# Deformable-convolution stage: hats ahead of the taps, transposes and interpolation in turn tap by tap

## The chip, the cores and the metric

One Trainium2 chip, one core. The metric is the device time of one launch in microseconds (us). Engines are named as in the profile: PE is TensorE (PEld its weight loads), DVE VectorE, ACT ScalarE, POOL GpSimd, SP the engine that issues most DMAs.

## The reference

The input is `x`, 8 images of 64 channels and 16 x 16 pixels. One launch computes a chain of blocks:

```python
# 1. group norm, then a 3x3 deformable convolution (64 -> 64) with offsets and masks from a 3x3 convolution:
v = corner(y0, x0) * (1 - wy) * (1 - wx) + corner(y0, x0 + 1) * (1 - wy) * wx \
    + corner(y0 + 1, x0) * wy * (1 - wx) + corner(y0 + 1, x0 + 1) * wy * wx    # for each pixel and tap
out = einsum('bgckhw,ogck->bohw', v * mask, w) + b                             # 9 taps, added to x
# 2. a 3x3 convolution with gates (sigmoid) and a 4x4 matrix normalised 20 times by rows and columns
# 3. causal attention, 8 heads; 4. a top-2 mixture of 8 experts (GELU, 256 wide)
# 5. a windowed attention sum;  6. a top-2 mixture of 16 experts (SiLU, 128 wide)
```

The change touches block 1 alone. Bilinear sampling there is written as products of "hats": the weight of input pixel (a, b) for the sampling point (sy, sx) is relu(1 - |sy - a|) * relu(1 - |sx - b|), times the mask.

## The kernel before, in words

Every engine has its own program, written out by hand; semaphores connect them, and each engine runs its program in order. Two images share the 128 partitions (64 channels each, `h` 0 and 1), so there are J = 4 pairs of images, 9 taps, and 36 tap steps `i`.

Block 1 goes like this.

- The offsets come out of a convolution (L1324, L1331). DVE adds biases (L838, L843).
- **U.** For each of 16 tiles of 128 pixels, PE multiplies the normalised input by the weights of all nine taps (L1351, six float32r matmuls, 576 columns in two PSUM banks). Three pairs of banks are used in turn, so tile n waits until tile n - 3 has been copied. `U_ACT` and `U_DVE` (L151, L152) say which engine copies which tile out of PSUM into `U`: ACT copies 0, 1, 2, 4, 6, 8 to 12 and 14 (L634), DVE copies 3, 5, 7, 13 and 15 (L854).
- **Hats.** For each pair of images `j`, DVE takes the difference of coordinate and grid (`hat_diff`, L857), ACT takes Abs (L642) and Relu(1 - x) (L645) in place, and DVE multiplies half of it with the mask (L876). Pair 0 is done among the U copies; pair j + 1 during the taps of pair j: its difference behind the first unit of products, its Abs and Relu behind taps 2 and 5.
- **Products.** A unit is three taps (`TRIPLE`); for each of 12 units DVE writes four products of 128 x 768 (L887) into `prods`, two buffers in turn. A unit waits until the transposes of the unit two before it are done.
- **Taps.** For a tap step PE transposes the products, eight 128 x 128 transposes into two PSUM banks out of six (L1379); ACT copies each bank into a slot of `ST` (L662), `ST_TAPS` = 6 slots of one tap; then PE interpolates (`interpolate`, L1363): four float32 matmuls of 64 output columns each, those of `h` 0 and 1 on the two column halves of the array, adding up nine taps in PSUM. PE first waits for all U copies (L1366, L1367). It works by units: three taps of transposes, then the interpolation of the three taps before them, so interpolation lags by three to six taps.
- **End of a pair.** DVE adds input and bias (`x1_image`, L867) once the nine taps are done, behind the second unit of products of the next pair, and takes statistics (L769). After the last pair a group norm follows, whose square root ACT takes (L602), and the second block begins.

## Time and profile before

| | us |
|---|---|
| median of 3 runs | 523.97 (523.0 to 524.02) |
| the profiled execution | 523.0 |
| its span, first to last instruction | 521.2 |
| PE busy | 464.2 (89%) |
| DVE busy | 361.1 (69%) |
| ACT busy | 266.6 (51%) |
| POOL busy | 170.7 (33%) |
| mean granted clock of PE | 0.965 |

The profiled execution is 1.8 us longer than its span, for what lies around the first and the last instruction. Busy shares are means over the whole span. A row of the profile gives line, engine, operation, output and inputs, and the number of instructions. Times in the rows count from the start of the span. Ends of matmuls are modelled, so the distance from one start to the next says more than a duration.

### The profile page before, as it was taken

The page shows a single profiled execution, that of the slowest core. Times are in us where ns is not written, and L with a number is a line of the kernel's source. Part 1 is how long each engine was busy: PE and PEld are TensorE (multiplying, and loading weights), DVE is VectorE, ACT ScalarE, POOL GpSimd, SP SyncE. Part 2 cuts the span into 40 slices and gives each one's busy share as a digit, 9 for nine tenths or more (in the row PEclk, how much of TensorE's full clock was granted, in tenths as well). Part 3 has the DMA queues.
Part 4 walks back from the last instruction along what each step waited for, and adds up shares of the span by engine and source line. Part 5 has one row for each costly group of instructions (what it writes and reads, how often), then busy time and mean ns, then how long its engine had stood idle before and what let it go on. Part 6 is the DMA issues. An engine that isn't in the chain of part 4 may idle for free.

```text
span 521.2 us, 9463 instructions
## 1 busy us (share of the span) xinstructions
PE 464.2 (89%) x3372; PEld 403.1 (77%) x3372; DVE 361.1 (69%) x1050; ACT 266.6 (51%) x631; POOL 170.7 (33%) x217
## 2 busy tenths in 40 slices
PE   0998999959239999999999999999999989989994
PEld 0687777734228898899999899999999878878893
DVE  3288778358866768978787634266477898787844
ACT  2468666521308897888897544444443223322230
POOL 4800000001312584572233324133263435434332
PEclk9999999979758999999999999999999999999997
DMA  8200000000120303000000000000000000000000
GB/s 201 95 2 1 2 1 1 0 1 1 33 48 3 80 3 82 1 3 1 2 2 1 2 0 2 1 1 0 3 1 0 1 3 0 1 14 8 2 11 10
DMA packets 5458, 8.14 MB, mean 16 GB/s; under 512 B 2850, under 2 KB 4514, under 8 KB 4900
## 3 DMA queue, kind: packets, MB, share of 16 engines
q1 hardware_dynamic: 5268, 7.43, 5.8%
q8 instruction: 27, 0.44, 0.4%
q10 hardware_dynamic: 144, 0.11, 0.1%
q14 instruction: 19, 0.16, 0.1%
HBM read 7.01 MB, written 0.52 MB: 14 GB/s over the span
## 4 chain that ended last, share of the span: by engine, by line
PE 69%; DVE 20%; ACT 4%; issue 4%; DMA 1%; POOL 0%; SPq 0%; DVEq 0%; ACTq 0%; POOLq 0%
PE PS L1651 10%; PE PS L1619 10%; PE PS L1636 9%; PE PS L1363 6%; PE PS L1600 6%; PE PS L1379 6%; PE PS L1524 4%; PE PS L1536 3%; PE PS L1324 2%; DVE M L934 2%; PE PS L1465 2%; PE PS L1553 2%; PE PS L1552 2%; ACT score_arena L721 2%; PE PS L1469 2%
## 5 line engine op out<-in xcount | busy, mean ns | idle before, releaser
L513 POOL TENSOR_TENSOR pr<-pr 128x512 f32<-128x512 f32 (+2 forms) x70 | 67.2, 960 | 108.6 <-DVE pr L1032 37.1
L753 ACT ACTIVATE VV<-PS 128x512 f32<-128x512 f32 x64 | 38.2, 597 | 86.8 <-PE PS L1651 86.8
L1619 PEld LDWEIGHTS PS<-wk,hid 128*128 128x128 f32 x512 | 66.6, 191 | 6.4 <-ACT hid L743 1.2
L1636 PEld LDWEIGHTS PS<-wk,hid 128*128 128x128 f32 x512 | 67.0, 191 | 5.7
L743 ACT ACTIVATE hid<-PS,wk 128x512 f32<-128x512 f32 x64 | 43.8, 687 | 49.2 <-PE PS L1600 49.2
L1619 PE MATMUL PS<-wk,hid 128*128 128x64 f32 x512 | 63.9, 268 | 0.7 <-ACT hid L743 0.7
L1636 PE MATMUL PS<-wk,hid 128*128 128x64 f32 x512 | 64.1, 268 | 0.0
L721 ACT ACTIVATE score_arena<-score_arena,nmx 128x128 f32<-128x128 f32 (+1 forms) x128 | 56.9, 447 | 13.7 <-DVE nmx L1127 13.2
L1258 DVE TENSOR_TENSOR hid<-VV,PS 128x512 f32<-128x512 f32 x64 | 43.8, 686 | 23.2 <-PE PS L1651 16.6
L1651 PE MATMUL PS<-YTs,WH 128*128 128x512 f32 x128 | 57.6, 450 | 1.8 <-DVE hid L1258 1.8
L1651 PE MATMUL PS<-YTs,WL 128*128 128x512 f32 x128 | 50.6, 395 | 0.0
L662 ACT ACTIVATE st_mem<-PS 128x512 f32<-128x512 f32 x72 | 36.5, 614 | 21.6 <-PE PS L1379 21.6
L887 DVE TENSOR_TENSOR prod<-hats 128x768 f32<-128x768 f32 x48 | 42.5, 951 | 0.1
L1524 PE MATMUL PS<-YTs,QH 128*128 128x128 f32 (+1 forms) x128 | 38.3, 323 | 0.0
L1536 PE MATMUL PS<-cst,score_arena 128*128 128x128 f32 x192 | 33.0, 280 | 4.4 <-ACT score_arena L721 3.9
L1379 PEld LDWEIGHTS PS<-cst,prod 128*128 128x128 f32 x288 | 31.3, 141 | 7.1 <-issue 3.5
L1379 PE MATMUL PS<-cst,prod 128*128 128x128 f32 x288 | 34.1, 275 | 2.8 <-DVE prod L887 1.9
L1168 DVE TENSOR_TENSOR pr<-PS,gate 128x512 f32<-128x512 f32 x48 | 30.8, 684 | 7.6 <-PE PS L1619 6.4
L1524 PE MATMUL PS<-YTs,QL 128*128 128x128 f32 (+1 forms) x128 | 36.1, 282 | 0.0
L490 POOL TENSOR_TENSOR lnst<-lnst,cst 128x4 f32<-128x4 f32 x16 | 16.3, 1022 | 56.4 <-DVE lnst L977 56.4
L1363 PE MATMUL PS<-st_mem,U 128*64 128x256 f32 x288 | 33.5, 383 | 0.0
L1019 DVE TENSOR_TENSOR QL<-PS,QH 128x512 fp32r<-128x512 f32 x32 | 22.1, 689 | 14.4 <-ACT QH L698 14.4
(223 smaller groups left out, 1049.4 us busy)
## 6 DMA issues: line engine op xcount, KB each, us to landing
stage<-in_wexp SPq DMA_DIRECT2D x6, 512.0 KB, 5.9
wk<-in_w SPq DMA_DIRECT2D x1, 1032.0 KB, 8.1
wa<-in_wat SPq DMA_DIRECT2D x1, 768.0 KB, 6.3
cst<-in_consts SPq DMA_DIRECT2D x1, 580.0 KB, 6.4
X<-in_x SPq DMA_DIRECT2D x2, 256.0 KB, 5.1
out<-X SPq DMA_DIRECT2D x16, 32.0 KB, 1.9
wc<-in_w SPq DMA_DIRECT2D x2, 183.5 KB, 6.0
score_arena<-in_wcv SPq DMA_DIRECT2D x2, 144.0 KB, 6.1
```

What stands on the lines that cost most here:

```text
L513: step(nc.gpsimd.tensor_tensor(buf[:, :, 0:width], buf[:, :, 0:width], buf[:, :, width:2 * width], ALU.add))
L721: ins = nc.scalar.activation(PR[:, s % 3, cols], MS[:, s % 3, cols], ACT.Exp, bias=nmx[:, s % 3, qt:qt + 1], scale=-1.0, accum_out=rsum[:, ...
L743: nc.scalar.activation(hid[:, n % 3], PS[:, n % 3, :], ACT.Gelu, bias=wk[:, W128["b1"]][:, e2:e2 + 1]).then_inc(gelu_done, 1)
L887: nc.vector.tensor_tensor(prods[unit % 2][:, b].rearrange("p k (a b) -> p k a b", a=HH), hk[:, 0].unsqueeze(3).to_broadcast([P, TRIPLE, HH ...
L1258: nc.vector.tensor_tensor(hid[:, n % 3], sil[:, n % 2], PS[:, (2 * n + 1) % 3, :], ALU.mult).then_inc(prod3_done, 1)
L1363: ins = mm(PS[h * C:(h + 1) * C, 5 + j % 2, 0:S], U[:, 4 * j + 2 * qt + h, k * C:(k + 1) * C], ST[:, v % ST_TAPS, h, qt], start=(k + qt == ...
L1379: ins = nc.tensor.transpose(PS[:, T_BANKS[m % 6], (2 * qt + pt) * P:(2 * qt + pt + 1) * P], prods[i // TRIPLE % 2][:, 2 * pt + h, k % TRIP ...
L1524: ins = mm(PS[:, s % 2, cols], w[:, a % 2, g, qt * P:(qt + 1) * P], YTs[:, a * S:a * S + (qt + 1) * P], start=(r == 0), stop=(r == 1))
L1536: ins = nc.tensor.transpose(PS[:, 3 + v % 2, k * P:(k + 1) * P], PR[:, v % 3, k * P:(k + 1) * P], ident)
L1619: ins = mm(accumulator(u, q, e % UNIT), hid[:, v % 3, q * P:(q + 1) * P], wk[:, W128["w2_2"]][:, r * C:(r + 1) * C], start=False, stop=(v ...
L1636: ins = mm(accumulator(u, q, e % UNIT), hid[:, v % 3, q * P:(q + 1) * P], wk[:, W128["w3"]][:, e * C:(e + 1) * C], start=True, stop=True)
L1651: ins = mm(PS[:, (2 * n + a) % 3, :], w[:, 1 + a, e * P:(e + 1) * P], YTs[:, c * CW:(c + 1) * CW], start=(k == 0), stop=(k == 1))
```

## The change

The diff does five things.

- `ST` has four slots of a tap in place of six; `prods` has three buffers in place of two, and a unit of products waits for the transposes of the unit three before it.
- PE works tap by tap: the transposes of tap i, then the interpolation of tap i - 1, and the last interpolation at the end.
- DVE takes the differences of all four pairs ahead of the products, with the copies of U tiles 3, 5 and 7 between them. ACT takes Abs and Relu of all four pairs among the U copies (steps 3 to 10 of its loop over the 16 tiles), and none among the taps.
- ACT copies U tiles 0, 1 and the even ones, DVE the odd ones from 3 on: tile 9 behind the second product of unit 0, 11 and 13 behind its fourth, 15 behind the first product of unit 1.
- The counts that PE waits for follow from that.

```diff
--- before.py
+++ after.py
@@ -147,9 +147,7 @@
     FILLS += attention_fills(_s)
 FILLS += [FIRST_FILLS[n] for n in sorted(FIRST_FILLS)] + [SECOND_FILLS[n] for n in sorted(SECOND_FILLS)] + [("oT", 3)]
 TRIPLE = 3
-ST_TAPS = 6
-U_ACT = (0, 1, 2, 4, 6, 8, 9, 10, 11, 12, 14)
-U_DVE = (3, 5, 7, 13, 15)
+ST_TAPS = 4
 SIDE = {name: n for n, name in enumerate(f for f in FILLS if f[0] in ("q", "v") and on_side(f))}
 FILL = {name: n for n, name in enumerate(f for f in FILLS if f not in SIDE)}
 FILLS = list(FILL)
@@ -241,7 +239,7 @@
                 GLP = tensor(first, "GLP", J, PADW, PADW, dtype=F32R)
                 WO = tensor(first, "WO", TAPS, 4 * NOFF, dtype=F32R)
                 OT = tensor(first, "OT", J, S)
-            prods = [tensor(early, f"prod{n}", PT * 2, TRIPLE, S) for n in range(2)]
+            prods = [tensor(early, f"prod{n}", PT * 2, TRIPLE, S) for n in range(3)]
         hats = hats_t[:]
         HC = U[:, 0:2].rearrange("p a b -> p (a b)")[:, 0:J * S].rearrange("p (j s) -> p j s", j=J)
         av = prods[0][:].rearrange("p b k q -> p (b k q)")[:, 0:3 * 512]
@@ -634,24 +632,22 @@
                 nc.scalar.activation(U[:, n, :].rearrange("p (a n) -> p a n", a=2), PS[:, slot:slot + 2, 0:288],
                                      ACT.Copy).then_inc(u_copied, 1)
 
-            def hat(j, part):
-
-                hj = hats[:, 4 * j:4 * j + 4].rearrange("p t k q -> p (t k q)")
-                if part == 0:
-                    act.wait_ge(hat_diff_ready, j + 1)
-                    nc.scalar.activation(hj, hj, ACT.Abs).then_inc(act_step, 1)
-                else:
-                    act.wait_ge(act_step, j + 1)
-                    nc.scalar.activation(hj, hj, ACT.Relu, bias=1.0, scale=-1.0).then_inc(hat_ready, 1)
-
             for n in range(NT):
-                if n in U_ACT:
+                if n % 2 == 0 or n == 1:
                     u_copy(n)
                 if n == 1:
                     act.wait_ge(mask_logits_ready, 4)
                     nc.scalar.activation(mask[:], mask[:], ACT.Sigmoid).then_inc(mask_ready, 1)
-                if n in (2, 4):
-                    hat(0, n // 2 - 1)
+
+                if 3 <= n <= 2 * J + 2:
+                    j = (n - 3) // 2
+                    hj = hats[:, 4 * j:4 * j + 4].rearrange("p t k q -> p (t k q)")
+                    if n % 2 == 1:
+                        act.wait_ge(hat_diff_ready, j + 1)
+                        nc.scalar.activation(hj, hj, ACT.Abs).then_inc(act_step, 1)
+                    else:
+                        act.wait_ge(act_step, j + 1)
+                        nc.scalar.activation(hj, hj, ACT.Relu, bias=1.0, scale=-1.0).then_inc(hat_ready, 1)
 
             for i in range(TAP_STEPS):
                 if i >= ST_TAPS:
@@ -661,8 +657,6 @@
                     act.wait_ge(st_ready, m + 1)
                     nc.scalar.activation(ST[:, i % ST_TAPS, h].rearrange("p t s -> p (t s)"), PS[:, T_BANKS[m % 6], :],
                                          ACT.Copy).then_inc(st_copied, 1)
-                if i % TAPS in (2, 5) and i < TAP_STEPS - TAPS:
-                    hat(i // TAPS + 1, i % TAPS // 5)
             sqrt(2, small[:, 0:J])
             act.wait_ge(qe_ready, 1)
             nc.scalar.activation(small[:, 8:8 + J], small[:, 8:8 + J], ACT.Sqrt).then_inc(qs_ready, 1)
@@ -853,13 +847,11 @@
                 slot = 1 + 2 * (n % 3)
                 nc.vector.tensor_copy(U[:, n, :].rearrange("p (a n) -> p a n", a=2), PS[:, slot:slot + 2, 0:288]).then_inc(u_copied_dve, 1)
 
-            def hat_diff(j):
+            for j in range(J):
                 nc.vector.tensor_tensor(chunk(j), coord[:, 4 * j:4 * j + 4].rearrange("p t k -> p (t k)").unsqueeze(2).to_broadcast([P, 8 * TAPS, WW]),
                                         c_("grid").unsqueeze(1).to_broadcast([P, 8 * TAPS, WW]), ALU.subtract).then_inc(hat_diff_ready, 1)
-
-            hat_diff(0)
-            u_copy(3)
-            u_copy(5)
+                if j >= 1:
+                    u_copy(2 * j + 1)
 
             def x1_image(j):
 
@@ -876,22 +868,17 @@
                 step(nc.vector.tensor_tensor(hx, hx, mask[:, 4 * j:4 * j + 4].rearrange("p t k -> p (t k)").unsqueeze(2).to_broadcast([P, 4 * TAPS, WW]),
                                              ALU.mult))
                 settle()
-                if j == 0:
-                    u_copy(7)
                 for t in range(TAPS // TRIPLE):
                     unit = 3 * j + t
-                    if unit >= 2:
-                        dve.wait_ge(st_ready, 2 * TRIPLE * (unit - 1))
+                    if unit >= 3:
+                        dve.wait_ge(st_ready, 2 * TRIPLE * (unit - 2))
                     for b in range(2 * PT):
                         hk = hats[:, 4 * j + b].rearrange("p (k c) q -> p c k q", c=2)[:, :, TRIPLE * t:TRIPLE * (t + 1)]
-                        nc.vector.tensor_tensor(prods[unit % 2][:, b].rearrange("p k (a b) -> p k a b", a=HH),
+                        nc.vector.tensor_tensor(prods[unit % 3][:, b].rearrange("p k (a b) -> p k a b", a=HH),
                                                 hk[:, 0].unsqueeze(3).to_broadcast([P, TRIPLE, HH, WW]),
                                                 hk[:, 1].unsqueeze(2).to_broadcast([P, TRIPLE, HH, WW]), ALU.mult).then_inc(prod_ready, 1)
-                    if unit == 0:
-                        u_copy(13)
-                        u_copy(15)
-                    if t == 0 and j < J - 1:
-                        hat_diff(j + 1)
+                        for m in {(0, 1): (9,), (0, 3): (11, 13), (1, 0): (15,)}.get((unit, b), ()):
+                            u_copy(m)
                     if t == 1 and j >= 1:
                         x1_image(j - 1)
             x1_image(J - 1)
@@ -1340,10 +1327,10 @@
                 for h in range(2):
                     n = 2 * ip + h
                     m = n - 3
-                    if m in U_ACT:
-                        pe.wait_ge(u_copied, U_ACT.index(m) + 1)
-                    elif m in U_DVE:
-                        pe.wait_ge(u_copied_dve, U_DVE.index(m) + 1)
+                    if m in (0, 1) or m >= 0 and m % 2 == 0:
+                        pe.wait_ge(u_copied, m + 1 if m < 2 else m // 2 + 2)
+                    elif m >= 3:
+                        pe.wait_ge(u_copied_dve, m // 2)
                     hs = slice(h * C, (h + 1) * C)
                     px = slice(pt * P, (pt + 1) * P)
                     for r, (gg, ww) in enumerate(((GH, DH), (GH, DL), (GL, DH))):
@@ -1364,8 +1351,8 @@
                                  ST[:, v % ST_TAPS, h, qt], start=(k + qt == 0), stop=(k + qt == TAPS))
                 ins.then_inc(tap_done, 1)
 
-            pe.wait_ge(u_copied, len(U_ACT))
-            pe.wait_ge(u_copied_dve, len(U_DVE))
+            pe.wait_ge(u_copied, NT // 2 + 1)
+            pe.wait_ge(u_copied_dve, NT // 2 - 1)
             for i in range(TAP_STEPS):
                 j, k = divmod(i, TAPS)
                 if k % TRIPLE == 0:
@@ -1377,13 +1364,11 @@
                     for qt in range(PT):
                         for pt in range(PT):
                             ins = nc.tensor.transpose(PS[:, T_BANKS[m % 6], (2 * qt + pt) * P:(2 * qt + pt + 1) * P],
-                                                      prods[i // TRIPLE % 2][:, 2 * pt + h, k % TRIPLE, qt * P:(qt + 1) * P], ident)
+                                                      prods[i // TRIPLE % 3][:, 2 * pt + h, k % TRIPLE, qt * P:(qt + 1) * P], ident)
                     ins.then_inc(st_ready, 1)
-                if i % TRIPLE == TRIPLE - 1 and i >= TRIPLE:
-                    for v in range(i - 2 * TRIPLE + 1, i - TRIPLE + 1):
-                        interpolate(v)
-            for v in range(TAP_STEPS - TRIPLE, TAP_STEPS):
-                interpolate(v)
+                if i >= 1:
+                    interpolate(i - 1)
+            interpolate(TAP_STEPS - 1)
 
 
             pe.wait_ge(x1_tile_ready, J)
```

## Rows read from the trace of the kernel before

**Rows 1.** The page: busy time, and the chain that ended last, by engine.
```profile
PE 464.2 (89%) x3372; PEld 403.1 (77%) x3372; DVE 361.1 (69%) x1050; ACT 266.6 (51%) x631; POOL 170.7 (33%) x217
...
PE 69%; DVE 20%; ACT 4%; issue 4%; DMA 1%; POOL 0%; SPq 0%; DVEq 0%; ACTq 0%; POOLq 0%
```

**Rows 2.** Chain in order of time, tap stage: start us, us, engine, tile, line, count.
```profile
43.21 2.84 PE PS L1379 x24
46.05 2.74 PE PS L1363 x24
...
106.56 0.50 DVE X L867
```

**Rows 3.** Timeline of TensorE's matmuls: start us, us, instructions merged, [idle before <-releaser].
```profile
38.52 2.81 PE L1379 MATMUL PS<-cst,prod 128*128 128x128 f32 x24 [0.92 <-ACT U L634]
43.21 2.84 PE L1379 MATMUL PS<-cst,prod 128*128 128x128 f32 x24 [1.89 <-DVE prod L887]
45.98 2.81 PE L1363 MATMUL PS<-st_mem,U 128*64 128x256 f32 x24
...
48.72 2.40 PE L1379 MATMUL PS<-cst,prod 128*128 128x128 f32 x20
...
98.34 2.84 PE L1379 MATMUL PS<-cst,prod 128*128 128x128 f32 x24
101.11 5.40 PE L1363 MATMUL PS<-st_mem,U 128*64 128x256 f32 x48
```

**Rows 4.** Weight loads: a run in the timeline; who waited (us, times, longest), 43.2 to 106.5.
```profile
48.72 2.60 PEld L1379 LDWEIGHTS PS<-cst,prod 128*128 128x128 f32 x24 [0.39 <-issue]
...
PEld PS L1379 <- issue: 3.5, 9, 0.4
...
PEld PS L1363 <- issue: 1.7, 10, 0.2
```

**Rows 5.** Timeline of DVE from the first hat on, and the weight load of U tile 3.
```profile
27.55 1.36 DVE L857 TENSOR_TENSOR hats<-coord,cst 128x1152 f32<-128x1152 f32 x1
28.14 0.29 PEld L1351 LDWEIGHTS PS<-DH,GH 64*128 64x128 f32 x2 [0.18 <-ACT U L634]
29.24 0.76 DVE L854 COPY U<-PS 128x576 f32<-128x576 f32 x1 [0.33 <-PE PS L1351]
...
32.06 0.76 DVE L876 TENSOR_TENSOR hats<-hats,mask 128x576 f32<-128x576 f32 x1 [0.77 <-ACT hats L645]
32.86 0.76 DVE L854 COPY U<-PS 128x576 f32<-128x576 f32 x1
33.53 3.55 DVE L887 TENSOR_TENSOR prod<-hats 128x768 f32<-128x768 f32 x4
37.00 1.42 DVE L854 COPY U<-PS 128x576 f32<-128x576 f32 x2
38.33 1.35 DVE L857 TENSOR_TENSOR hats<-coord,cst 128x1152 f32<-128x1152 f32 x1
39.60 5.30 DVE L887 TENSOR_TENSOR prod<-hats 128x768 f32<-128x768 f32 x6
```

**Rows 6.** Timeline of ScalarE, from the copy of U tile 2 on.
```profile
28.73 0.65 ACT L634 ACTIVATE U<-PS 128x576 f32<-128x576 f32 x1
29.26 1.18 ACT L642 ACTIVATE hats<-hats 128x1152 f32<-128x1152 f32 x1
30.31 0.66 ACT L634 ACTIVATE U<-PS 128x576 f32<-128x576 f32 x1
```

**Rows 7.** Timeline of ScalarE among the taps, at the start and at the end.
```profile
43.91 3.04 ACT L662 ACTIVATE st_mem<-PS 128x512 f32<-128x512 f32 x6 [0.64 <-PE PS L1379]
...
99.10 3.04 ACT L662 ACTIVATE st_mem<-PS 128x512 f32<-128x512 f32 x6 [2.47 <-PE PS L1379]
```

**Rows 8.** Windows: PE, PEld, DVE, ACT, POOL busy (count), PEclk, DMA share, GB/s.
```profile
43.20:106.50 63.30, 63.29 (x552) 48.35 (x552) 42.50 (x51) 40.06 (x73) 0.00 (x0) 1.00 0.00 1
...
109.50:116.40 6.90, 3.87 (x8) 2.11 (x9) 4.87 (x26) 3.40 (x6) 0.01 (x1) 0.51 0.01 2
```

## The prediction

> **What bounds the kernel now.** The page comes first: TensorE is busy 89% of the span and carries 69% of the chain that ended last [rows 1]. That is a mean over stages, so next comes the chain in order of time, for the stage that the change touches [rows 2]. From 43.21 us to the end of the last L1363, 101.11 + 5.40 = 106.51 [rows 3], it is nothing but two lines of TensorE in turn: the transposes of L1379 and the interpolating matmuls of L1363. A turn is three taps: 24 transposes, then 24 matmul records (12 float32 matmuls, two records each). No other engine is in it. After it stands one DVE add (106.56), and the chain goes on through vector work. So the stage is TensorE bound, and what the change does to the last L1363 matmul moves the rest of the kernel with it, one to one.
>
> The timeline shows what a turn is made of [rows 3]. Runs of transposes begin at 43.21 and, ten turns on, at 98.34: (98.34 - 43.21) / 10 = 5.51 us a turn. Of this the interpolation works 24 x 0.108 = 2.59, 0.108 being (5.40 - 2.81) / 24, the added length of the double run at the end for its 24 more records. The transposes work 24 x 0.109 = 2.62: from the weight loads (2.60 - 0.14) / 23 = 0.107 each, with 0.14 for the last one [rows 4], from the matmul rows (2.84 - 2.40) / 4 = 0.110, and I take 0.109. That leaves 5.51 - 5.21 = 0.30 us in each turn in which nothing is done (0.28 with 0.110, 0.35 with 0.107). It lies at the joints: the weight-load queue shows 0.39 us of idle time before a run of transposes (nine times, 3.5 us in all) and 0.17 before one of interpolation (ten times, 1.7), put down to "issue" [rows 4]. A semaphore isn't its cause: inside the double run at 101.11 each tap has its own wait and the records keep their 0.108. The joint is where 128-column transposes give way to matmuls on 64 columns, two side by side, and back.
>
> **The change, part by part.**
>
> *Interleaving tap by tap.* Before, T0-5, I0-2, T6-8, I3-5, ... (T transposes, I interpolation) has 11 joints T to I and 10 back. After, T0, T1, I0, T2, I1, ... T35, I34, I35 has 35 and 34: 24 more of each. The matmuls are the same. Price: 24 x 0.30 = +7.2 us (6.7 to 8.4 by the bounds above). Below nothing it can't go unless a short run escapes the joint, which is a rival. No other work covers it, as TensorE is the bound. By the trace the joint costs 0.30 a pair. The Trainium skill, page "TensorEngine Tiling (Array Packing)", section "Key Properties", says that changing the tiling mode drains TensorE; its page "TensorE: Matmul & The Clock Gate", section "Single matmul latency", gives a constant of 398 / 2.4 = 166 ns beside the columns of a lone matmul, so an estimate by it is two drains, 0.33 a pair and 8.0 us in place of 7.2. The measured row decides.
>
> *The first product wait.* Before, T0-2 runs from 38.52, ends at 41.33, and TensorE then idles for the second unit of products until 43.21 [rows 3, 5]; against where the next transpose would have begun (41.17) that is 2.04 us. After, I0 and I1 and their joints lie in it: T3 begins 0.87 + 2 x 2.04 = 4.95 us after T0, 2.04 being a tap's 8 x 0.109 + 8 x 0.108 + 0.30. The second unit is ready earlier (below), so the idle time goes: -2.04 us. What is late next is TensorE itself.
>
> *The front: hats and U copies.* T0 waits for all 16 copies of U. Now two of the eight ScalarE hat passes and one of the four DVE differences lie ahead of that; after, all of them do, and DVE copies 3, 5, 7, 9, 11, 13, 15. I add up both queues, start to start, from their rows [rows 5, 6]:
> DVE, from 27.55: four differences at 1.27 (38.33 to 39.60) = 5.08; six copies ahead of copy 15 at 0.67 (1.42 - 0.75) = 4.02; the mask product 0.80 (32.06 to 32.86); five products at 0.87 ((3.55 - 0.95) / 3) = 4.35. Copy 15 starts at 41.80 and ends 0.76 later, at 42.56.
> ScalarE, from its copy of tile 2 at 28.73, up to which nothing changes: five copies ahead of copy 12 at 0.53 (28.73 to 29.26) = 2.65, eight hat passes at 1.05 (29.26 to 30.31) = 8.40. Copy 12 starts at 39.78 and ends at 40.4. Tile 15 reuses its banks and needs 1.10 us from first weight load to copy (28.14 to 29.24), so it is there at about 41.6: DVE doesn't wait for it.
> Before, the last DVE copy ends at 37.00 + 1.42 = 38.42 and the first transpose starts 0.10 later, at 38.52 [rows 3, 5]; after, at 42.56 + 0.10 = 42.66: +4.14 us. The bounds: 0 if the hats hid wholly, and 5 if the near tie between the two queues adds waits; I take the sum. The second unit of products ends at 41.80 + 0.67 + 2 x 0.87 + 0.95 = 45.16, and T3 wants it at 42.66 + 4.95 = 47.61: covered by 2.4 us, and should that cover go, T3 waits.
>
> *Buffers.* Six ST slots become four and interpolation follows one tap behind in place of three to six. From the first transpose of a tap, its two ScalarE copies are done after 0.70 + 0.49 + 0.60 = 1.79 us (43.21 to 43.91, then 3.04 us for six) [rows 3, 7]. Its interpolation begins 2.04 + 0.97 = 3.01 us after that transpose: 1.2 us to spare, so the slots cost nothing. ScalarE needs 0.98 us of each 2.04. The wait of a copy on a slot looks four taps back and is done by then. Products have three buffers for two; DVE needs 4 x 0.87 = 3.5 us a unit where TensorE will take 6.1. The add of a pair (about a us with its statistics) waits behind the second unit of the next pair for I8, which ends a tap period after T0 of that pair; the third unit behind it is wanted five taps, 10 us, later. So this costs nothing. Hats no longer come from ScalarE between taps: it had 2.47 us idle a turn [rows 7], so this gains nothing either.
>
> *Behind the stage.* The last products, the square root's table load and the statistics follow in the same order. The load comes behind the last ScalarE copy, as now, which ends 1.1 us before the last interpolation does, and the group norm works for some us before it needs the root. No gain or loss.
>
> **Sum.** +4.14 - 2.04 + 7.2 = +9.3 us. The last L1363 record would end near 115.8 in place of 106.5. The profiled execution took 523.0 us (521.2 span and 1.8 around it), so it becomes 532.3; the median of the runs shown, 523.97, lies 1.0 above, and with it the forecast is 533.3 us.
>
> **Rivals.**
> *The joints are free in short runs (the other side).* If TensorE could load the next weights across a joint while the last matmuls run, all 0.30 would go, the eleven now paid too: +4.14 - 2.04 - 3.3 = -1.2, 522.8 us. It decides from a pair of joints below (3.3 - 2.1) / 35 = 0.03 us, where the change breaks even. The rows are against it: the weight queue stands idle at every joint, though all it loads is ready [rows 4]. The Trainium skill, "TensorE: Matmul & The Clock Gate", section "Step-by-step: what each phase is for", says that weight loads are pulled ahead of running matmuls; inside a run the trace agrees, at the joints it doesn't.
> *The hats hide.* If the front didn't grow, +5.2: 529.2 us. For it: DVE has 0.33 and 0.77 idle there [rows 5]. Against: the sums alone come to 42.6 with no idle time in them.
> *The clock falls.* The granted clock is 1.00 (2.4 GHz) from 43.2 to 106.5 and half of that (1.2 GHz) from 109.5 for 6.9 us after TensorE's pause behind the stage [rows 8]. In the thinner front after the change TensorE waits more often, up to a us at a time. One such stretch in the stage would cost up to half of 6.9, +3.4: 536.7 us. Against: no wait of it comes near the two us at the end of the first unit, which the clock outlived.
> *The tap lag is too short.* If a copy came more than 1.2 us late, every interpolation would wait; 0.2 each is 35 x 0.2 = +7 more: 540.3 us. The ScalarE rows leave room, so it's unlikely.
>
> **Chances.** Forecast 0.74; free joints 0.06; hats hide 0.06; clock 0.08; lag 0.04; joints at half price (529.7) 0.02. About 0.2% (1 us) is what a measurement of this kernel tells from no change. Only the free joints come near it, split between faster (0.03) and same (0.03); slower has 0.94. The likeliest case alone spans 532.3 to 535 (joints at 6.7 to 8.4, front by half a us). The range reaches up to the clock case, 536.8, and down to 530.6 for partial hiding, leaving out the free joints, the hidden hats and the long waits.
>
> **What would show it.** Right: the first L1379 near 42.7; runs of 8 transposes and 8 matmul records with 2.04 us from one to the next, and 0.39 and 0.17 idle in the weight queue some 34 times each; no wait on products at T3; the DVE add of the last image near 115.8. Wrong: a tap period near 1.74 (joints free), ScalarE named as what interpolation waits for, a granted clock below 1 between 28 and 116, or the first transpose before 40.

## The result, and the profile after

The changed kernel took 538.58 us in the median of 4 runs (536.41 to 541.28), the kernel before 523.59 beside it: a ratio of 1.0295 (95% interval 1.026 to 1.0331), 15 us slower. All 21 executions of the changed kernel on record, those of a later set among them, took 536.1 to 541.28 us. The forecast of 533.3 us had the sign and more than half of the size, but the time lies outside its range, 530.6 to 536.8.

The profiled execution took 539.86 us, its span 538.1. The page after gives busy time and the chain by engine as in [rows 1], and the granted clock in 40 slices:

```profile
PE 481.7 (90%) x3372; PEld 408.9 (76%) x3372; DVE 362.0 (67%) x1052; ACT 268.0 (50%) x629; POOL 170.5 (32%) x217
...
PEclk9986999997965999999999999999999989999998
...
PE 71%; DVE 17%; ACT 5%; issue 4%; DMA 1%; POOL 0%; SPq 0%; DVEq 0%; ACTq 0%; POOLq 0%
```

PE has the same 3372 matmul records and is busy 17.5 us longer with them. The line of the clock says where to look first: apart from some slices between 9 and 13 and the last, low in both kernels, it is below full in slices 3 and 4, inside the changed stage, and in one late slice (the 33rd). Before, it read

```profile
PEclk9999999979758999999999999999999999999997
```

with nothing low before the group norm (slice 9) and nothing between the attention and the last slice.

Timeline of TensorE after (columns as in [rows 3]): the first tap, a stretch at full clock, and the end of the stage.

```profile
44.42 3.65 PE L1366 MATMUL PS<-cst,prod 128*128 128x128 f32 x16 [0.90 <-ACT U L632]
48.00 1.85 PE L1350 MATMUL PS<-st_mem,U 128*64 128x256 f32 x8
49.78 1.09 PE L1366 MATMUL PS<-cst,prod 128*128 128x128 f32 x8
...
59.97 1.09 PE L1366 MATMUL PS<-cst,prod 128*128 128x128 f32 x8
61.00 1.08 PE L1350 MATMUL PS<-st_mem,U 128*64 128x256 f32 x8
62.01 1.09 PE L1366 MATMUL PS<-cst,prod 128*128 128x128 f32 x8
63.03 1.08 PE L1350 MATMUL PS<-st_mem,U 128*64 128x256 f32 x8
64.05 1.09 PE L1366 MATMUL PS<-cst,prod 128*128 128x128 f32 x8
...
118.05 1.95 PE L1350 MATMUL PS<-st_mem,U 128*64 128x256 f32 x16
```

From 59.97 on a tap takes 62.01 - 59.97 = 2.04 us, the figure of the forecast. But the first two taps of transposes, 16 records, take 3.65 us where 16 x 0.109 would be 1.74: they run at half the clock. The windows say for how long (columns as in [rows 8]):

```profile
28.00:36.00 8.00, 7.05 (x57) 6.14 (x55) 7.96 (x10) 7.85 (x11) 0.00 (x0) 1.00 0.01 3
36.00:49.70 13.70, 12.68 (x59) 10.57 (x57) 12.74 (x17) 8.26 (x12) 0.00 (x0) 0.50 0.00 0
49.70:120.00 70.30, 70.30 (x554) 46.12 (x552) 37.23 (x46) 38.05 (x69) 0.00 (x0) 1.00 0.00 1
...
438.70:445.50 6.80, 6.80 (x26) 6.03 (x25) 4.80 (x11) 1.19 (x2) 1.88 (x2) 0.50 0.02 5
```

For 13.7 us in the front and the first taps, and for 6.8 us in the second experts, TensorE had 1.2 GHz. The same place of the second experts before, right behind the same pause:

```profile
424.50:431.00 6.50, 6.48 (x44) 5.82 (x45) 6.32 (x14) 1.80 (x4) 2.11 (x2) 1.00 0.02 5
```

44 matmul records in 6.5 us there, 26 in 6.8 us after.

So the whole difference of the spans, 16.9 us, splits at three marks: the first U copy (27.44 before, 28.15 after), the first transpose (38.52 and 44.42) and the end of the last interpolation (106.51 and 118.05 + 1.95 = 120.00).

| stretch | before | after | difference | forecast |
|---|---|---|---|---|
| start to first U copy | 27.44 | 28.15 | +0.7 | 0 |
| first U copy to first transpose ("front") | 11.08 | 16.27 | +5.2 | +4.14 |
| first transpose to last interpolation ("taps") | 67.99 | 75.58 | +7.6 | +5.16 |
| from there to the end ("tail") | 414.7 | 418.1 | +3.4 | 0 |

What was forecast is 9.3 of it. The rest is 1.05 in the front, 2.4 in the taps, 3.4 in the tail, and a start that moves from one execution to the next (the first U copy came between 27.3 and 29.2 us in all profiles of this study). DVE's first instruction, which waits for the input's DMA, began at 6.86 us before and at 7.04 after; that is 0.18 of the 0.7, and the rest of it wasn't traced.

### The profile page after: what moved, and what is told of

It reads as the page before. It is cut to its first block, busy times and chain, and to the rows that moved or that the text cites. A ratio compares the mean times of both kernels' runs of the same rounds, so it can differ in the third digit from the quotient of the medians.

```text
span 538.1 us, 9464 instructions
## 1 busy us (share of the span) xinstructions
PE 481.7 (90%) x3372; PEld 408.9 (76%) x3372; DVE 362.0 (67%) x1052; ACT 268.0 (50%) x629; POOL 170.5 (32%) x217
## 4 chain that ended last, share of the span: by engine, by line
PE 71%; DVE 17%; ACT 5%; issue 4%; DMA 1%; POOL 0%; SPq 0%; DVEq 0%; ACTq 0%; POOLq 0%
PE PS L1636 11%; PE PS L1604 10%; PE PS L1621 9%; PE PS L1366 7%; PE PS L1350 7%; PE PS L1585 6%; PE PS L1509 3%; PE PS L1521 3%; PE PS L1311 2%; DVE M L921 2%; ACT score_arena L715 2%; PE PS L1450 2%; PE PS L1537 2%; PE PS L1538 2%; PE PS L1437 1%
## 5 line engine op out<-in xcount | busy, mean ns | idle before, releaser
L1621 PEld LDWEIGHTS PS<-wk,hid 128*128 128x128 f32 x512 | 68.7, 196 | 5.9
L1604 PEld LDWEIGHTS PS<-wk,hid 128*128 128x128 f32 x512 | 66.6, 191 | 6.4 <-ACT hid L737 1.2
L737 ACT ACTIVATE hid<-PS,wk 128x512 f32<-128x512 f32 x64 | 43.8, 687 | 49.2 <-PE PS L1585 49.2
L1621 PE MATMUL PS<-wk,hid 128*128 128x64 f32 x512 | 65.7, 272 | 0.0
L1604 PE MATMUL PS<-wk,hid 128*128 128x64 f32 x512 | 63.9, 268 | 0.7 <-ACT hid L737 0.7
L1245 DVE TENSOR_TENSOR hid<-VV,PS 128x512 f32<-128x512 f32 x64 | 43.8, 686 | 26.8 <-PE PS L1636 17.9
L1636 PE MATMUL PS<-YTs,WH 128*128 128x512 f32 x128 | 58.7, 459 | 2.1 <-DVE hid L1245 2.1
L658 ACT ACTIVATE st_mem<-PS 128x512 f32<-128x512 f32 x72 | 39.3, 595 | 36.0 <-PE PS L1366 36.0
L1366 PEld LDWEIGHTS PS<-cst,prod 128*128 128x128 f32 x288 | 32.4, 146 | 14.5 <-ACT st_mem L658 8.5
L1366 PE MATMUL PS<-cst,prod 128*128 128x128 f32 x288 | 40.8, 287 | 0.9 <-ACT U L632 0.9
L1350 PE MATMUL PS<-st_mem,U 128*64 128x256 f32 x288 | 39.6, 398 | 0.0
```

The costliest lines, as they stand in the source:

```text
L737: nc.scalar.activation(hid[:, n % 3], PS[:, n % 3, :], ACT.Gelu, bias=wk[:, W128["b1"]][:, e2:e2 + 1]).then_inc(gelu_done, 1)
L1245: nc.vector.tensor_tensor(hid[:, n % 3], sil[:, n % 2], PS[:, (2 * n + 1) % 3, :], ALU.mult).then_inc(prod3_done, 1)
L1350: ins = mm(PS[h * C:(h + 1) * C, 5 + j % 2, 0:S], U[:, 4 * j + 2 * qt + h, k * C:(k + 1) * C], ST[:, v % ST_TAPS, h, qt], start=(k + qt == ...
L1366: ins = nc.tensor.transpose(PS[:, T_BANKS[m % 6], (2 * qt + pt) * P:(2 * qt + pt + 1) * P], prods[i // TRIPLE % 3][:, 2 * pt + h, k % TRIP ...
L1604: ins = mm(accumulator(u, q, e % UNIT), hid[:, v % 3, q * P:(q + 1) * P], wk[:, W128["w2_2"]][:, r * C:(r + 1) * C], start=False, stop=(v ...
L1621: ins = mm(accumulator(u, q, e % UNIT), hid[:, v % 3, q * P:(q + 1) * P], wk[:, W128["w3"]][:, e * C:(e + 1) * C], start=True, stop=True)
```

## The experiments

Two theories stood at the beginning. **Joints:** every change between transposes and interpolation costs 0.30 us a pair, and the interleaving costs 24 pairs, less the product wait. **Clock:** everything beyond 9.3 us is the granted clock, which fell in the front because TensorE has less to do between the U tiles there, and in the second experts behind a pause that is in both kernels. Against them stood that the short runs themselves bring the clock down or cost more than the joints, that the four slots are too few, and that the low stretches are chance. All marks of the profiles, in us:

| kernel | first U copy | front | taps | tail | median |
|---|---|---|---|---|---|
| before | 27.44 | 11.08 | 67.99 | 414.7 | 523.6 to 524.7 beside the others |
| after | 28.15 | 16.27 | 75.58 | 418.1 | 538.58 |
| after, again | 27.70 | 16.26 | 75.49 | 418.1 | 539.63 |
| interleaving only | 28.50 | 11.08 | 73.10 | 414.4 | 529.42 |
| front only | 28.03 | 16.28 | 68.00 | 416.9 | 531.34 |
| front undone | 28.47 | 11.08 | 73.11 | 415.9 | 528.92 |
| front filled, 128 rows | 28.04 | 16.93 | 73.07 | 417.0 | 536.93 |
| pause filled | 28.43 | 16.27 | 75.22 | 414.9 | 536.80 |
| both filled, 128 rows | 29.24 | 16.93 | 73.07 | 416.0 | 536.56 |
| both filled, 64 rows | 28.57 | 15.24 | 73.11 | 416.0 | 534.29 |
| same unit | 28.64 | 11.08 | 66.19 | 414.5 | 522.12 |
| long runs | 28.57 | 11.07 | 65.30 | 414.5 | 521.26 |
| long runs, pause filled | 27.33 | 11.08 | 65.30 | 414.4 | 520.57 |

**Interleaving only.** On the kernel before:

```diff
-                if i % TRIPLE == TRIPLE - 1 and i >= TRIPLE:
-                    for v in range(i - 2 * TRIPLE + 1, i - TRIPLE + 1):
-                        interpolate(v)
-            for v in range(TAP_STEPS - TRIPLE, TAP_STEPS):
-                interpolate(v)
+                if i >= 1:
+                    interpolate(i - 1)
+            interpolate(TAP_STEPS - 1)
```

> The kernel before with the tap-by-tap order on TensorE alone (ST keeps six slots, products two buffers, hats and U copies as before). Theory (joints): 24 more pairs of joints at 0.30 us are +7.2, the product wait of 2.04 us at the first unit goes, so the last interpolation ends 5.2 us later than before and the kernel takes 523.6 + 5.2 = 528.8 us, with a tap period of 2.04 us and the clock full through the stage. Rival (short runs are what lets the clock fall): a low-clock stretch in the stage, 532 us or more.

Measured: 529.42 us, ratio 1.0092 (1.0064 to 1.012); taps 73.10 us, so +5.11 for the expected +5.16. The window over the stage has 73.11 us of PE busy at full clock:

```profile
39.00:113.00 74.00, 73.11 (x576) 48.35 (x576) 48.10 (x58) 46.02 (x79) 0.00 (x0) 1.00 0.00 1
```

Short runs alone don't bring the clock down, and cost what the joints cost.

**Front only.** The kernel after with taps by units of three, `ST_TAPS = 6` and two product buffers again, its front kept.

> The kernel before with the front of after alone (all hats and differences ahead of the taps, U copies split as after), taps by units of three, six ST slots, two product buffers. Theory (thin front): TensorE waits for copies between U tiles, and the granted clock halves there as it did in after (36.0 to 49.7 us). First transpose at 43.4 with a full clock, 44.4 with the low one; the product wait of the first unit shrinks; low clock costs 3.5 in all; 523.6 + 4.1 + 3.5, less up to 1 us of the product wait = 530 to 531 us. Rival (the fall needs the short runs too): full clock, 527.5 us.

Measured: 531.34 us, ratio 1.0126 (1.0098 to 1.0154). The front took 16.28 us and the clock was half from 38.4 us for 10.2 us: the thin front alone is enough. The time lies 0.3 us above the expected 530 to 531; a low stretch of 3.4 us in the second experts, in the profile from about 431 us on, wasn't expected. Timeline of TensorE, the first taps:

```profile
44.31 7.54 PE L1366 MATMUL PS<-cst,prod 128*128 128x128 f32 x48 [0.90 <-ACT U L632]
51.78 2.81 PE L1350 MATMUL PS<-st_mem,U 128*64 128x256 f32 x24
```

Units 0 and 1 of transposes stand in one row here: the product wait is gone. The slow transposes fill its place, which is why the taps took 68.00 us as before in spite of the low clock.

**Front undone.** The kernel after with hats and U copies as before; tap-by-tap order, four slots and three product buffers kept.

> After with the front undone: hats and U copies as before, the tap-by-tap order, four ST slots and three product buffers kept. Theory: the same as with the interleaving alone, 528.8 us, since the slots and buffers cost nothing; clock full in the stage. Rival (four slots are too few): later than the interleaving alone by more than 1 us, with TensorE waiting for ScalarE's copies.

Measured: 528.92 us, ratio 1.0086 (1.0057 to 1.0116); taps 73.11 us against 73.10 with six slots and two buffers. The buffers cost nothing and gain nothing.

**Front filled.** After, with filler matmuls behind some U tiles, where TensorE waited:

```diff
+FILLERS = {5: 2, 7: 3, 9: 1, 10: 3, 11: 3, 12: 1, 13: 2, 15: 4}
...
                     ins.then_inc(u_ready, 1)
+                    for _ in range(FILLERS.get(n, 0)):
+                        mm(PS[:, 7, :], GH[:, 0, 0:P], GH[:, 0:2].rearrange("p a b -> p (a b)"), start=True, stop=True)
```

> After with 19 filler matmuls (512 columns into the unused bank 7, results not used) between the U tiles, where TensorE waited for copies. Theory (thin front): TensorE is busy there, the clock stays full, the first transpose comes at 43.4 to 43.8 us and the stage ends 3 to 3.5 us earlier than in after, 538.6 - 3.3 = 535.3 us, less another 3.2 where the second experts see no low stretch. Rival (the low stretch has another cause, such as the time since the start): it stays, and the time is 538.6 or more.

Measured: 536.93 us. The window that was at half clock in after is at full clock here, and the taps take 73.07 us:

```profile
36.00:49.70 13.70, 13.70 (x89) 9.94 (x88) 12.19 (x15) 9.02 (x14) 0.00 (x0) 1.00 0.00 1
```

So it was the thin work of TensorE in the front that let the clock fall; whether the short gaps or the sparser matmuls between them matter more, fillers that add to both don't tell. The time came out 1.6 above the expectation: the first transpose was at 44.97 us, not at 43.4 to 43.8. The fillers use all 128 rows of the array, the U matmuls 64. They held U up: DVE idled 1.10 us before its copy of tile 13 and 0.41 before that of tile 15, both times for TensorE. A low stretch in the second experts (3.4 us from 438.5) was there again.

**After, again.** The changed kernel unaltered, with another set of runs.

> The changed kernel once more, on the chip of the three beside it. Theory: 538.6 us in the median with a spread of some us; a low-clock stretch again from about 36 us (thin front), of 7 to 14 us; the one in the second experts in some executions only. Rival (chance): no low stretch in the front, 535 us.

Measured: 539.63 us, ratio 1.0294 (1.0264 to 1.0324). The low stretches began at 35.3 (13.7 us) and 438.1 us (6.8 us), 0.6 to 0.7 us ahead of those of the first profile, the first U copy 0.45 us ahead. The one in the front isn't chance. For the one in the second experts the profiles agree, but three of the 21 executions took 536.1 to 536.44 us at a mean clock of 0.960, the others 537.1 us or more at 0.949 to 0.955. With the pause filled (below) the profile has 0.961, so these three probably ran without the late stretch; they have no profile that would show it.

**Pause filled.** After, with fillers in the pause of the second experts:

```diff
+                if (name, c) == ("yC", 3):
+                    take(name, c)
+                    for _ in range(5):
+                        mm(PS[:, 7, :], WH[:, 0, 0:P], WH[:, 0, 0:CW], start=True, stop=True)
+                    pe.wait_ge(y2_ready, yts[0])
+                else:
+                    pe.wait_ge(y2_ready, yts[0])
+                    take(name, c)
```

> After with five filler matmuls (512 columns, bank 7, results not used) in the 1.50 us pause of TensorE in the second experts, ahead of the transposes of the last window's input (L1437). Theory (pause): the low-clock stretch that began at 438.7 us in after doesn't come, the stage from the last GELU to the end takes 141.0 us in place of 144.2, the median is 535.4 to 536.5 and the runs lie closer together. Rival (the stretch comes without the pause too): median 538.6 as in after.

Measured: 536.80 us, ratio 1.0233 (1.0205 to 1.0261), 0.3 us above the expected 535.4 to 536.5 and 2.8 below after again, which ran beside it. The four runs lie within 1.2 us (after: 4.9, after again: 2.0). The timeline of TensorE at the pause, first of after, then of this kernel, and its window:

```profile
438.20 0.67 PE L1437 MATMUL PS<-cst,Y 128*128 128x128 f32 x4 [1.50 <-DVE Y L981]
438.80 0.80 PE L1636 MATMUL PS<-YTs,WH 128*128 128x512 f32 x1
439.39 0.63 PE L1636 MATMUL PS<-YTs,WL 128*128 128x512 f32 x1
439.82 1.80 PE L1621 MATMUL PS<-wk,hid 128*128 128x64 f32 x8
```

```profile
436.47 1.31 PE L1437 MATMUL PS<-WH 128*128 128x512 f32 x5
438.15 0.66 PE L1443 MATMUL PS<-cst,Y 128*128 128x128 f32 x4 [0.36 <-DVE Y L981]
438.75 0.50 PE L1642 MATMUL PS<-YTs,WH 128*128 128x512 f32 x1
439.09 0.39 PE L1642 MATMUL PS<-YTs,WL 128*128 128x512 f32 x1
...
431.00:450.00 19.00, 18.64 (x123) 16.34 (x122) 17.74 (x39) 5.58 (x10) 7.91 (x9) 1.00 0.01 2
```

In after, the first 512-column matmul behind the pause takes 0.80 us, and the run of eight behind it 1.80; with the pause filled the first takes 0.50, and the clock stays full. The tail falls from 418.1 to 414.9 us.

**Full width.** The kernel with the interleaving alone, each interpolating matmul on 128 columns:

```diff
-                        ins = mm(PS[h * C:(h + 1) * C, 5 + j % 2, 0:S], U[:, 4 * j + 2 * qt + h, k * C:(k + 1) * C],
-                                 ST[:, v % ST_TAPS, h, qt], start=(k + qt == 0), stop=(k + qt == TAPS))
+                        kk = min(k, TAPS - 2)
+                        ins = mm(PS[:, 5 + j % 2, 0:S], U[:, 4 * j + 2 * qt + h, kk * C:(kk + 2) * C],
+                                 ST[:, v % ST_TAPS, h, qt], start=(k + qt + h == 0), stop=(k + qt + h == TAPS + 1))
```

> A probe on the kernel with the interleaving alone: each interpolating matmul takes 128 columns of U in place of 64 and writes all 128 PSUM partitions, so TensorE works on its full width on both sides of each joint; the interpolation's values are not computed. The eight records of a tap then run one after the other, 8 x 0.216 = 1.73 us. Theory (the joint is the change between full width and two column halves): no joint is left, a tap takes 0.87 + 1.73 = 2.60 us, and no idle time stands before the weight loads. Rival (the joint comes from changing between transposes and float32 matmuls of two records, whatever their width): 2.90 us a tap.

Measured, timelines of matmuls and of weight loads:

```profile
64.76 1.89 PE L1364 MATMUL PS<-st_mem,U 128*128 128x256 f32 x8
66.49 1.04 PE L1380 MATMUL PS<-cst,prod 128*128 128x128 f32 x8
67.36 1.89 PE L1364 MATMUL PS<-st_mem,U 128*128 128x256 f32 x8
...
66.27 1.01 PEld L1380 LDWEIGHTS PS<-cst,prod 128*128 128x128 f32 x8
67.25 1.60 PEld L1364 LDWEIGHTS PS<-st_mem,U 128*128 128x128 f32 x8
```

67.36 - 64.76 = 2.60 us a tap, and no idle time before either kind of weight load, against 0.39 and 0.17 in [rows 4]. The operations, their waits and the change from float32 records to transposes are the same as in the kernel with the interleaving alone; only the width of the matmul differs, and with it that of its weight load. So the joint is the change from full width to two column halves and back. The Trainium skill's page "TensorEngine Tiling (Array Packing)", section "Key Properties", says that a change of the tiling mode drains the engine. The probe agrees: without the change the idle time is gone. It is no faster kernel (551.17 us in its one execution), as two halves side by side do the interpolation in half the time (0.86 for 1.73 us a tap).

**Both filled**, first with the 128-row fillers of the front.

> After with both sets of filler matmuls, those between the U tiles and those in the pause of the second experts (bank 7, results not used). Theory (what the forecast missed is the clock): neither low stretch comes; 539 - 2.0 - 3.2 = 533.8 us, 9.5 to 10 above the kernel before, with its profiled stage as with the front filled alone. Rival (something else besides the clock costs time): 535 us or more without a low stretch in the two places.

Measured: 536.56 us. No low stretch in either place, yet 2.8 us above the expectation: the front again took 16.93 us, a cost of the fillers that the expectation had left out, and the start was late (29.24). So the fillers' shape was changed to that of their neighbours, `mm(PS[:, 7, :], GH[0:C, 0, 0:P], GH[0:C, 0:2]...)`, one fewer behind tile 15. On 64 rows a filler can run beside a U matmul of the other image, as the trace shows (one of each starts at 37.82 us); whether that or the change of shape made the difference wasn't separated.

> After with both sets of fillers as before, but those of the front on 64 rows of the array like the U matmuls around them, and one fewer. With the front filled on all 128 rows the first transpose came 16.93 us after the first U copy, though the clock was full, against 15.2 by the forecast's sum: the fillers changed the tile shape and held U up. Theory (front worth 4.14 us, stage 73.1, no clock loss): first transpose 15.2 to 15.7 us after the first U copy with a full clock, the median 533.5 to 534.5 us. Rival (the front's sum was too small even at full clock): 16.3 or more without a low stretch, 535.5 us or more.

Measured: 534.29 us (533.64 to 534.7), ratio 1.0171 (1.0128 to 1.0215). The front took 15.24 us for the forecast's 42.66 - 27.44 = 15.22, the taps 73.11 for 73.15:

```profile
27.00:44.00 17.00, 15.28 (x121) 12.58 (x121) 16.34 (x26) 13.71 (x18) 0.00 (x0) 1.00 0.00 1
44.00:118.00 74.00, 72.92 (x576) 48.13 (x574) 43.16 (x55) 40.26 (x73) 0.00 (x0) 1.00 0.00 1
```

This is the change with the two low stretches that it had added taken away: 9.6 us above the 524.7 of before beside it, where the forecast had 9.3. By the interval of the ratio it is 6.7 to 11.3, so the medians bear the sum out no more closely than that. By the marks the spans differ by 11.7 us: 1.1 in the start, 4.16 in the front, 5.12 in the taps and 1.3 in the tail. The last was in no sum: the tail of both filled kernels is 416.0 us against 414.7 with no low stretch in the second experts. The time is lost in the attention, between 50 and 159 us behind the stage; no run isolates its cause.

**Same unit.** The joints suggested a kernel better than both. On the kernel before, the interpolation of a unit comes right behind its own transposes, so that it fills the product wait:

```diff
+                if i % TRIPLE == TRIPLE - 1:
+                    for v in range(i - TRIPLE + 1, i + 1):
+                        interpolate(v)
```

> The kernel before with each unit's interpolation right behind its own transposes: T0-2, I0-2, T3-5, I3-5, ... Theory (joints and first wait): the 2.04 us wait for the second unit of products is filled, for one more pair of joints at 0.30; 1.7 us less, 524.15 - 1.7 = 522.4 us, first transpose to last interpolation 66.3 us in place of 68.0. Rival (the lag was needed): interpolation waits for ScalarE's last copy of the unit, 0.2 us or more in each of 12 units, and the kernel is as slow as before or slower.

Measured: 522.12 us (9 runs), ratio 0.9955 (0.9934 to 0.9977); taps 66.19 us. Interpolation didn't need its lag.

**Long runs.** The same, with `RUNS = {2: 0, 8: 3, 14: 9, 20: 15, 26: 21, 32: 27, 35: 33}`: behind tap `i` the taps from `RUNS[i]` to `i` are interpolated.

> The kernel before with runs of six taps behind the first unit: T0-2, I0-2, T3-8, I3-8, T9-14, I9-14, ..., T33-35, I33-35, 7 joints to interpolation and 6 back in place of 11 and 10. Theory: 4 pairs less are -1.2, the first wait filled -2.04; first transpose to last interpolation 64.8 us, the kernel at 520.9 us. Rival (products run dry): with two buffers the second unit of a run comes late and TensorE waits for DVE, so that it gains less than the same-unit order or nothing.

Measured: 521.26 us (8 runs), ratio 0.9935 (0.9913 to 0.9957); taps 65.30 us, half a us over the expectation, from the rival in small: one run of transposes found its second unit of products late.

```profile
50.58 5.40 PE L1364 MATMUL PS<-st_mem,U 128*64 128x256 f32 x48
55.91 2.84 PE L1380 MATMUL PS<-cst,prod 128*128 128x128 f32 x24
59.09 2.84 PE L1380 MATMUL PS<-cst,prod 128*128 128x128 f32 x24 [0.34 <-DVE prod L888]
61.86 5.40 PE L1364 MATMUL PS<-st_mem,U 128*64 128x256 f32 x48
```

A third product buffer beside six slots, which could take this wait away, wasn't tried.

**Long runs, pause filled.**

> The kernel before with the long runs, and the five filler matmuls in the pause of the second experts. Theory: where the low stretch there comes in some executions of the long runs it goes, so the median is that of the long runs, 521.3 us, or up to 1 us less, with less spread. Rival (the fillers delay the stage): 521.8 us or more.

Measured: 520.57 us (10 runs, 519.55 to 523.35), ratio 0.9935 (0.9912 to 0.9958). The ratio is that of the long runs without fillers, whose profile had no low stretch in the second experts; the spread didn't shrink. Whether the fillers gain anything there stays open. The long runs beat both kernels either way.

## Why the prediction missed

**Joints: right, in size and cause.** 24 more pairs at 0.30 us and the lost product wait make +5.16; measured +5.11 with the interleaving alone. The idle time in the weight queue that the forecast leaned on is the tell-tale: it vanished with the change of width. The rival in which it is free in short runs is out. In after, 22 of the idle times of 0.39 are put down to ScalarE's copies and nine to "issue":

```profile
PEld PS L1366 <- ACT st_mem L658: 8.5, 22, 0.4
PEld PS L1350 <- issue: 6.0, 36, 0.2
PEld PS L1366 <- issue: 3.7, 9, 0.6
...
PEld PS L1350 <- ACT st_mem L658: 0.6, 2, 0.3
...
62.01 0.86 PEld L1366 LDWEIGHTS PS<-cst,prod 128*128 128x128 f32 x8 [0.39 <-ACT st_mem L658]
64.05 0.86 PEld L1366 LDWEIGHTS PS<-cst,prod 128*128 128x128 f32 x8 [0.39 <-issue]
```

(Columns as in [rows 4], from 44 to 120 us, then two runs of weight loads.) It is the same idle time: it has the same length under either name, and the copy for which the transposes wait is that of three taps before. The last row of the waits is all that interpolation waited for copies.

**The front: right at full clock.** Queue by queue, start to start, gave 15.22 us from the first U copy to the first transpose; 15.24 was measured with the clock held up. The hats did not hide. DVE's last U copy, first with both filled (64 rows), then its copies of tiles 13 and 15 in after:

```profile
42.95 0.76 DVE L849 COPY U<-PS 128x576 f32<-128x576 f32 x1
```

```profile
41.52 0.76 DVE L848 COPY U<-PS 128x576 f32<-128x576 f32 x1 [0.50 <-PE PS L1338]
...
43.56 0.76 DVE L848 COPY U<-PS 128x576 f32<-128x576 f32 x1 [0.42 <-PE PS L1338]
```

At full clock DVE came to its copy of tile 15 42.95 - 28.57 = 14.38 us behind the first U copy; the forecast's sum gives 41.80 - 27.44 = 14.36. In after it waited twice, 0.92 us in all, for U matmuls at half clock; that is most of the 1.05.

**Buffers and lag: right.** 73.11 us with four slots and three buffers, 73.10 with six and two; interpolation waited for a copy twice, 0.6 us in the weight queue, which is not to be seen in the total.

**The clock: this step failed.** The forecast priced it as a rival at 0.08 and 3.4 us in one place. It came in every profile of the changed front that had no fillers (four of four: after, after again, front only, pause filled), and in the second experts as well. In the stage it cost 1.05 us in the front and 2.4 in the taps, 3.5 in all. So the chance was wrong, and that the price was right is luck: 3.4 was half of a stretch of 6.9 us seen behind the stage, and the stretch that came was 13.7 us long. Some 8.4 us of it lay in the front, where DVE's queue bounds and the slower matmuls cost 1.05, and 5.3 in the taps, where TensorE bounds and nearly half of them was lost.

The argument against it was the one 1.89 us wait of [rows 3], which the clock had outlived. That wait stood alone, though. The front after is thin in another way: in the 8 us before the clock fell the records leave two gaps, of 0.41 and 0.50 us, and TensorE starts 57 matmul records. Before, it starts 67 in the same window and is busy 7.84 us in place of 7.05, more often with two tiles side by side on the two halves of the rows. These are windows of before (columns as in [rows 8]):

```profile
28.00:36.00 8.00, 7.84 (x67) 6.89 (x66) 6.33 (x8) 7.04 (x13) 0.00 (x0) 1.00 0.01 3
30.40:38.40 8.00, 7.04 (x61) 6.00 (x58) 7.06 (x10) 5.79 (x10) 0.00 (x0) 1.00 0.00 1
```

The second is as little busy as the 8 us in after, with nearly as few records, and the transposes behind it still ran at full clock. So busy time and the number of records don't tell the two apart, and what does is open. Filling the front kept the clock up in three variants of three. One gap that did no harm says nothing of a thin stretch.

The second place was not in the sum at all; the forecast found "no gain or loss" behind the stage and said that what the change does to the last L1363 matmul "moves the rest of the kernel with it, one to one". The tail's work is the same and it did move with the stage, but TensorE's pause of 1.50 us in it is answered by a full clock before and by half the clock for 6.8 us after, 3.2 to 3.4 us more. The pause and the instructions around it are the same, and what differs is when it comes and what went before; kernels with the same tail have no low stretch there (before, interleaving only, same unit, long runs), one of 3.4 us (front undone, front only, front filled), or one of 6.8 (after, twice). Whether the shift alone decides, and which of the three it brings, stays open; filling the pause removed it in the three variants of after where it was tried. The forecast had the low stretch behind the stage in its rows (6.9 us from 109.5) and used it only for a price; it didn't look at the tail's own pauses.

**Sum.** +9.3 forecast, +3.5 clock in the stage, +3.4 clock in the tail and +0.7 from a later start are the 16.9 us between the two spans. The 1.3 us that the filled kernels lose in the attention show that the tail's share isn't settled to the last us.

## What to carry to other kernels

Count how often TensorE changes between full width and column tiles, take its price from the period of a turn less the work in it, and use the idle time in the weight queue only to find the place (0.39 and 0.17 us stood there for a price of 0.30); group the work so that it changes seldom, as long as the buffers hold. When a change thins out the matmuls of a stretch, even with no long idle time in it, give a fall of the clock a real chance, for the stage and for the pauses behind it that a shift will move; here it came. Fillers of the same shape as their neighbours show what the clock costs.

## What the runs showed of the hardware

- The joint between 128-column transposes and float32 matmuls on two column halves is 0.30 us a pair at 2.4 GHz; with matmuls on 128 columns it is nothing. Fillers on 128 rows between matmuls on 64 rows cost the front 16.93 - 15.24 = 1.7 us against fillers on 64 rows, one fewer of them.
- The granted clock fell to half at 36.0 us behind 8 us in which TensorE was recorded busy for 7.05, with no gap above 0.5 us, and came back at 49.7 us, five us into the taps. With the front filled it didn't fall. Before, 8 us with 7.04 busy, ahead of the first transpose, were passed at full clock.
- A pause of 1.50 us was followed by a full clock in some kernels and by half the clock for 3.4 or 6.8 us in others, with the same instructions around it.
